# Deformable conv and mixture of experts: token groups in nine chunks in place of ten

## The diff under test

The list of chunk sizes changes: the groups 3 to 31 are cut otherwise. Everything else follows from it.

```diff
-CHUNKS = (3, 4, 4, 4, 4, 4, 3, 2, 2, 2)
+CHUNKS = (3, 4, 6, 6, 4, 3, 2, 2, 2)
```

## The program it belongs to

```python
# x: (4, 256, 64, 64) float32
def _layer(x):
    x = x + deform_conv3x3(_ln_c(x))     # 9 taps: offsets and mask from a 3x3 conv, bilinear samples, 256 -> 256
    t = _to_tokens(x)                    # 16384 tokens x 256
    t = t + moe(_ln_t(t))                # moe(v) = v + sum of the top 2 of 8 experts
    return _from_tokens(t, x)

def _moe(tokens, router_w, w1, b1, w2, b2):
    probs = softmax(tokens @ router_w.T)
    rw, re = top_k(probs, 2)
    rw = rw / rw.sum(-1)
    combine = zeros((N, E)).at[arange(N)[:, None], re].set(rw)
    out = tokens
    for e in range(8):
        h = gelu(tokens @ w1[e] + b1[e])
        out = out + combine[:, e:e + 1] * (h @ w2[e] + b2[e])
    return out
```

## The kernel as it stood

| | |
|---|---|
| median of 3 runs | 2769.07 us (2768.53 to 2775.81) |
| the profiled execution | 2777.97 us, span 2776.1 us |
| PE busy | 2497.0 us (90%) |
| DVE busy | 2132.3 us (77%) |
| POOL busy | 1946.6 us (70%) |
| ACT busy | 1483.5 us (53%) |
| PE busy, DMA share in 1500 to 2000 us | 478.15 of 500 us, 0.95 |
| PE busy, DMA share in 2500 to 2600 us | 79.73 of 100 us, 0.51 |
| the chain at the end | `yout` of a late block at 2736.87 us; "issue" of 14.60 us from 2739.78 |

### One profiled run, no edit

The page is one execution under the profiler, slowest core; times in us unless marked ns, Lnnn a source line. Parts: engine busy times, 40 slices in busy tenths (PEclk is TensorE's granted clock), DMA queues, the critical chain, the costliest instruction groups (busy, mean ns, idle before and its releaser), DMA issues.

```text
span 2776.1 us, 52938 instructions
## 1 busy us (share of the span) xinstructions
PE 2497.0 (90%) x14164; PEld 2048.4 (74%) x14164; DVE 2132.3 (77%) x6795; ACT 1483.5 (53%) x3547; POOL 1946.6 (70%) x1842
## 2 busy tenths in 40 slices
PE   5688878999899999999999999999899999998896
PEld 3467666787788877787788877788777877877663
DVE  4689887889788887888788888888687777785332
ACT  3444445565556655555556555565455555554452
POOL 2488876777777776777777777777777777774642
PEclk8899999999999999999999999999999999999996
DMA  5989888999999998999999999999999999984653
GB/s 171 353 316 353 324 322 309 339 346 332 347 326 348 355 340 322 343 337 329 337 349 339 359 337 337 344 331 333 321 311 332 321 330 336 348 312 162 189 172 99
DMA packets 344283, 868.09 MB, mean 313 GB/s; under 512 B 45868, under 2 KB 162740, under 8 KB 343864
## 3 DMA queue, kind: packets, MB, share of 16 engines
q0 software_dynamic: 193664, 684.44, 68.3%
q1 hardware_dynamic: 150328, 180.28, 19.2%
HBM read 723.90 MB, written 140.65 MB: 311 GB/s over the span
## 4 chain that ended last, share of the span: by engine, by line
PE 61%; DVE 11%; DMA 8%; issue 7%; POOL 7%; ACT 4%; SPq 1%; ACTq 0%; DVEq 0%; POOLq 0%
PE ps_conv L1216 22%; PE ps_f L1236 8%; PE ps_y L1259 8%; DVE samp L910 6%; DMA patch<-patch_table,idx_ring 6%; PE ps_t L1192 6%; PE ps_m L1149 5%; POOL patch L594 4%; PE ps_n L1331 2%; PE ps_f L1227 2%; ACT samp L684 2%; PE ps_n L1294 1%; POOL z_rows L547 1%; DMA zin<-z_rows 1%; PE ps_n L1328 1%
## 5 line engine op out<-in xcount | busy, mean ns | idle before, releaser
L910 DVE SCALAR_TENSOR_TENSOR samp<-patch,w_ring,samp 128x256 f32<-128x256 f32 x3456 | 1498.4, 476 | 303.6 <-ACT samp L684 300.9
L594 POOL DMA_INDIRECT patch<-patch_table,idx_ring x1152 | 1253.5, 1088 | 466.3 <-issue 267.7
L1216 PE MATMUL ps_conv<-convw,sampT 128*128 128x256 f32 x4608 | 1119.3, 384 | 27.3 <-ACT sampT L691 27.2
L1216 PEld LDWEIGHTS ps_conv<-convw,sampT 128*128 128x128 f32 x4608 | 838.8, 193 | 124.3 <-ACT sampT L691 32.9
L684 ACT ACTIVATE samp<-patch,w_ring 128x256 f32<-128x256 f32 x1152 | 538.1, 512 | 193.0 <-DMA patch<-patch_table,idx_ring 187.7
L691 ACT COPY sampT<-ps_t 128x512 f32<-128x512 f32 x576 | 338.5, 588 | 362.0 <-PE ps_t L1192 360.0
L1236 PE MATMUL ps_f<-zinT,w1e 128*128 128x128 f32 x2384 | 334.4, 284 | 70.1 <-ACT zinT L719 68.4
L1236 PEld LDWEIGHTS ps_f<-zinT,w1e 128*128 128x128 f32 x2384 | 300.0, 193 | 125.1 <-ACT zinT L719 120.3
L1259 PE MATMUL ps_y<-w2s,hT 128*128 x1304 | 345.5, 388 | 48.2 <-DVE yout L944 47.5
L1192 PE MATMUL ps_t<-ident,samp 128*128 128x128 f32 x2304 | 355.7, 278 | 32.4 <-DVE samp L910 32.3
L568 POOL DMA_INDIRECT ygot<-y_rows,yslot x256 | 269.2, 1052 | 155.4 <-issue 69.2
(11 more groups left out here) (152 smaller groups left out, 1983.2 us busy)
## 6 DMA issues: line engine op xcount, KB each, us to landing
zin<-z_rows SPq DMA_DIRECT2D x326, 136.0 KB
y_rows<-yout SPq DMA_DIRECT2D x326, 128.0 KB
patch_table<-xt SPq DMA_DIRECT2D x96, 256.0 KB, 6.7
patch<-patch_table,idx_ring POOLq DMA_INDIRECT x1152, 6.7
xb<-xg SPq DMA_DIRECT2D x32, 512.0 KB, 6.8
out<-shared SPq DMA_DIRECT2D x32, 512.0 KB, 5.1
shared<-xg SPq DMA_DIRECT2D x24, 512.0 KB, 6.7
patch<-xg SPq DMA_DIRECT2D x8, 512.0 KB, 5.1
```

What stands on the lines that cost most here:

```text
L594: nc.gpsimd.indirect_dma_start(patch[:, n % GRING], None, table, bass.IndirectOffsetOnAxis(idx_ring[:, g % RING, s:s + 1], 0)).then_inc(s_ ...
L910: ins = nc.vector.scalar_tensor_tensor(samp[:, n % SRING], src, w_ring[:, g % RING, c, s:s + 1], samp[:, n % SRING], ALU.mult, ALU.add)
L1216: ins = nc.tensor.matmul(dst, sampT[:, j % TRING, h, cc], convw[:, k, cc], start=False, stop=(k == TAPS - 1 and cc == CC - 1), skip_group_ ...
```

## A guess before measuring

It took PE (busy about 95%) and the DMA engines (share 0.94) as both near full in the main loop. Main loop -38, late blocks +21, joins alone +14 sum to -3 us: likeliest 2766 us, range 2748 to 2786 us.

## On the chip

Run time went up by 1.5%.

The changed kernel takes 2808.47, 2817.37 and 2820.5 us; a fourth execution of 9222.9 us is disturbed and left out of the comparison (the median with it is 2818.93 us). The kernel before has a median of 2772.44 us in four runs. The ratio after to before is 1.0151, 95% interval 1.0118 to 1.0184: the change makes the kernel 1.5% slower, some 42 us, where 3 us less was forecast. The profiled executions have spans of 2776.1 us before and 2806.7 us after, 30.6 us apart. The kernel before was run 25 times more with the experiments and took 2757.98 to 2781.77 us, so of two single traces a difference of a few us says nothing.

A forecast was written before the change was run, and what follows sets the result against it.

The forecast's parts named there:

- The main loop gives 38 us: Main loop: 14 blocks, 4 joins and one chunk end fewer, 22 + 8 + 7.5, about 38 us less; range 25 to 50.
- one price for a block, 1.6 us: Main loop: two blocks and a join cost 5.0 us together, split as 1.6 a block and 2 a join.
- a way to the other side: Main loop: iterations 17 to 22 free almost nothing, dense ones cost 2.6 us a block; gives only 22 us, ending near 2782.
- Late blocks and joins add 35 us: Behind the last conv group: seven more late blocks with their joins add 21 us, joins alone some 14 us.
- Seven more late blocks: Behind the last conv group: an iteration some 18 us, 3.0 us a block; seven more, with their joins, add 21 us.
- more joins alone at the end: After the last block: two and a half more joins, 27 us, less most of 14.6 us of waiting; some 14 us added.

The follow-up runs named there:

- run 25: Not a label but a count: the kernel before, unchanged, was run 25 times more with the experiments and took 2757.98 to 2781.77 us.

## Looking back

### Why the prediction was wrong, and where it was right

**The main cause.** The kernel became 1.5% slower, some 42 us (2808 to 2820 us for 2772), where 3 us less was forecast. The change puts 48 blocks where 39 were, 12 to an iteration, into four iterations (29 to 32) in which the front stages still run, and it moves blocks and joins behind the last conv group. The first costs 30 us, which is what the lighter iterations ahead of them had saved (31 us); the second costs 35 us. That placement is the cause, and not having nine chunks of 319 blocks, is shown by nine even chunks with the same 319 blocks: 2760.8 us, against 2808 to 2820 us for the change and 2768.7 us for the kernel before.

**"The main loop gives 38 us": wrong, it gave 4.** This is the step that failed. It took one price for a block, 1.6 us, from two kinds of iteration (7.75 and 9.75 blocks), and counted blocks, with 2 us for a join and 7.5 us for the end of a chunk. By these prices iterations 17 to 22 were to give 32 us and gave 18; 23 to 28 were to give 18 and gave 13; 29 to 32 were to cost 12 and cost 30. The price of a block isn't one number:

- Below 8 blocks an iteration it is small. Iterations 17 to 22 lost 19 blocks and one join and became 18 us shorter: with the join at 2 us, some 0.8 us a block. PE's idle time rose from 22.5 to 39.1 us.
- At 12 blocks an iteration, with the front stages on, it is 3.4 us (nine blocks more, 30.2 us, and that with one join fewer). Half of that is PE's own time (14.7 us more busy), the other half is idle time.
- The added idle time is mostly a wait for a buffer, which the forecast didn't see. PE may write the one result buffer `ps_y` only behind DVE's sum of the block before, and the plan has that sum four steps behind a block's begin, PE's next result only two steps behind it where the next block begins one step later. In the four dense iterations 24 of 48 blocks do, and ahead of 17 of them PE waited, 16.3 us in all; before the change 6 of 39 did. With the sum moved one step forward and nothing else, the changed kernel went from 2808 to 2820 us down to 2781.5 us, its four dense iterations from 341.0 to 320.6 us and PE's idle time in them from 28.6 to 12.8 us; the same shift was worth 7 us in the kernel before. Between the two chunk lists 20 us are left with the shift where there were 42, so the wait is about half of the loss. In the traces of the two kernels with the shift the larger chunks give 28 us in the main loop, inside the 25 to 50 us that the forecast allowed; what lies behind it costs 42.
- That the placement costs without any change of the chunks was seen in the kernel before with all its blocks 1.5 steps apart: the same 326 blocks, 2930 us in place of 2769 us. Ahead of iteration 33 its iterations with 12 blocks take some 87.5 us and those with five 76.8 to 81.7, so it pays for the dense ones and gets nothing back for the sparse ones.

The forecast also named a way to the other side: the sparse iterations free almost nothing, the dense ones cost PE's full price, and the main loop gives only 22 us. That had the right direction and part of the mechanism, and was still 18 us too kind to the main loop: it priced the dense block at 2.6 us of matmul time and left the wait for the buffer out.

**"Late blocks and joins add 35 us": right in sum, in part by luck.** Seven more late blocks were to cost 21 us and cost 16.0 (212.9 to 228.9 us); more joins alone at the end were to cost 14 and cost 18.8 (37.4 to 56.2 us); the two misses, 5 us each, cancel. Five joins at 10.7 to 11.0 us each stand there for two joins and one wait of 14.6 us. They are there because at most one join is made in an iteration: with the larger chunks four more iterations (22, 23, 28 and 29) pass without one, since no chunk's blocks are stored by then, and that is never caught up. With nine even chunks, where only two joins are left behind the last block as before the change, the part behind the last blend takes 250.5 us (250.3 before, 285.2 after).

**What the sparse iterations are held by.** Neither PE's work nor the amount of data: with 16 us less of PE's busy time iterations 17 to 22 took 446.0 us in place of 446.6, with an eighth of x loaded 446.5 us. In the second case the rate fell from 334 to 322 GB/s at the same time, so they weren't at a limit of bandwidth. In the Trainium skill, the page "DMA: Bandwidth & Descriptors", section "Where 436 GB/s comes from", puts HBM at about 358 GB/s for each core. The mean of this stretch, 334 GB/s, stands under that figure, but slices of 11 us of the same stretch moved up to 412 GB/s, over it, so here it was no ceiling. The waits of that stretch put what is left on the sample gathers:

```profile
ACT samp L684 <- DMA patch<-patch_table,idx_ring: 45.7, 39, 2.4
```

This is the kernel after, iterations 17 to 22, ACT waiting for a gather to land; in the kernel before it is 5.3 us, 4 times, in those iterations. In the kernel with all blocks 1.5 steps apart an iteration without any block took 88.7 us, 56.2 of them with ACT waiting for gathers, at 275 GB/s. That the gathers hold these iterations is read from waits and not shown by an experiment, and what sets their pace (the issue on POOL, 1.1 us each, or the chain of landing, blend and the next free slot) stays open.

**Why the buffer wasn't doubled.** A second `ps_y` should take the wait away without touching the plan, and `ps_y` has only half the 512 columns of `ps_m` and `ps_n`. The Trainium skill, page "PSUM — Partial Sum Buffer", section "PSUM bank collisions raise a hardware error", says that PE writing and DVE reading one bank in the same partitions collide even in different columns, so the halves of a bank are no two buffers; no run here shows it, and it wasn't tried. The kernel's eight PSUM tensors take all eight banks.

### What to carry to other kernels

Price a moved piece of work by where it lands, not by its mean: in a software pipeline a block's price was 0.8 us in iterations held by something else, and 3.4 us where PE was nearly full, half of it PE's own time and half a wait for a single buffer. Before packing work denser, compare the distance between two uses of each buffer with the number of steps from its write to its last read, and take the smallest distance and not the mean: 1.5 steps were one and two in turn, and in the dense iterations PE waited only ahead of blocks that came one step apart. And count what can only go once an iteration: work held back by a larger chunk comes out at the end, alone and uncovered.

### What the runs showed of the hardware

With only joins left, the granted clock of PE averages 0.52 of full speed (0.55 before). From 2752.7 us to the end it is 0.50 throughout, 1.2 GHz in place of 2.4, with PE busy 34.91 of 54.0 us; in the 14.6 us ahead of that it was 1.00, with PE busy 10.94 us:

```profile
2738.00:2752.60 14.60, 10.94 (x58) 7.18 (x57) 5.07 (x12) 5.08 (x12) 4.84 (x6) 1.00 0.42 137
2752.70:2806.70 54.00, 34.91 (x76) 13.62 (x76) 13.51 (x32) 8.16 (x14) 28.46 (x30) 0.50 0.39 125
```

In the PE timeline four transposes of a join (`ps_n L1328`) take 1.09 us there and 0.60 us among the late blocks, and the two products behind them (`ps_n L1331`) 2.07 us and 1.12. A join has two such pairs, so by these rows the clock costs some 2.9 us of the 10.7 to 11.0 us from one lone join to the next (an estimate). So a lone join is dear twice, through its chain of PE and ACT turns on one buffer and through the clock.

The DMA share is a poor gauge of room: with 0.9 MB less to move an iteration it fell only from 0.93 to 0.92 in iterations 17 to 22, the rate fell from 334 to 322 GB/s, and the time stayed.
